# Fp16 parts with power-of-two scales for the experts' products, and unread products in front of TensorE's waits

### Which function is being tuned?

```python
x = x + xattn(layernorm(x), ctx, ctx, mask)      # 16 batches, 100 queries, 361 keys, 16 heads of 16
n = layernorm(layernorm(x)) * norm_g + norm_b    # the routing's tokens
logits = einsum('bnd,esd->bnes', n, layernorm(slot_embeds, slot_g, slot_b) * scale)   # E 16, S 64, D 256
dispatch = softmax(logits, axis=1)               # over tokens
combine = softmax(logits over (e, s))            # over all slots
slots = einsum('bnd,bnes->besd', n, dispatch)
gate = gelu(slots @ Wg + bg)                     # Wg, Wu: 256 x 512 of each expert
up = slots @ Wu + bu
eout = (gate * up) @ Wd + bd                     # Wd: 512 x 256 of each expert
out = x + einsum('bns,bso->bno', combine, eout)
```

### What was edited?

The operands of gate, up and down become fp16 parts instead of fp32r parts, with the same three products for one. So that fp16 can hold them, each expert's weights are scaled by a power of two made from their largest absolute value: VectorE takes maxima along the free axis, SyncE sends them to DRAM and back to all partitions, and a chain of short VectorE instructions (11 for gate and up, 5 for down) makes the scales of the next pair while the present one runs. The scales are undone in the Gelu's `scale`, in the scaled up bias and where the down result gets its bias. The tokens carry a scale too, from the largest norm_g and norm_b. For the first pair the weights of gate, up and down (2 MB and 1 MB) are loaded once more near the end of attention, into tiles that are then free, and their maxima are taken there. The splits of Wd move one or two chunks earlier in a unit, and the split of the second expert's gate and up of the first pair moves from routing's end into the first unit. In the first steps of attention, at both seams and in the first and last steps of routing, TensorE makes products of the identity with itself, 128 columns in float32, that nobody reads, ahead of certain waits.

```diff
+def stay_busy(nc, keep, bank, times):
+
+    for _ in range(times):
+        nc.tensor.matmul(bank[:, 0:P], keep["ident"][:], keep["ident"][:], start=True, stop=True)
...
+            if t == B - 3:
+                load_hidden_bias(sp, a, keep)
+                sp.wait_ge(dev_ready, B)
+                sp.wait_ge(base_ready, 4)
+                for e in range(2):
+                    for i, n in enumerate(("Wg", "Wu")):
+                        half = x_full[:, BH * e + 4 * i:BH * e + 4 * i + 4, :].rearrange("p b d -> p (b d)")
+                        sp.dma_start(half.rearrange("p (c f) -> p c f", c=2), a[n][e].rearrange("(c p) f -> p c f", p=P)).then_inc(first_in[0], 16)
+            if t == B - 2:
+                sp.wait_ge(seT_done, SC // 2)
+                for e in range(2):
+                    sp.dma_start(slot[:, FC * e:FC * e + FC, :], a["Wd"][e].rearrange("(c p) d -> p c d", p=P)).then_inc(first_in[1], 16)
+            if t == B - 1:
+                share_hidden(sp, keep, 0)
+                share_down(sp, keep, 0)
...
+                    dve.wait_ge(keep["bias_in"], 32)
+                    max_hidden_bias(nc, dve, keep, 0)
+                    dve.wait_ge(first_in[0], 64)
+                    for e in range(2):
+                        max_of(nc, keep["max_hidden"][:, e:e + 1], x_full[:, BH * e:BH * e + BH, :].rearrange("p b d -> p (b d)"), keep["hidden_top"])
+                if t == B - 1 and s == AT["att"] + 1:
+                    dve.wait_ge(first_in[1], 32)
+                    for e in range(2):
+                        max_of(nc, keep["max_down"][:, e:e + 1], slot[:, FC * e:FC * e + FC, :].rearrange("p c d -> p (c d)"), keep["down_top"])
+                if t == B - 1 and s == AT["attT_out"] + 1:
+                    hidden_scales(nc, dve, keep, 0)
...
-                    stay_busy(6 if u == 0 else 2)
+                    value_products(6 if u == 0 else 2)
+                if t == 0:
+                    if u == 0:
+                        pe.wait_ge(seT_ready, SC)
+                    stay_busy(nc, keep, out_ps[0], 6 if u == 0 else 2 if u < 2 else 0)
...
+                    if t < 0:
+                        stay_busy(nc, keep, out_ps[0], (8, 2, 4)[t + 3])
                     pe.wait_ge(xl_ready, p + 1)
                     pe.wait_ge(k_lo, 2 * p + 1)
...
+                    if t == B:
+                        stay_busy(nc, keep, proj[0], 8)
                     pe.wait_ge(att_ready, b)
...
-                if t == B - 1:
-                    weights_hi(nc, act, keep, 1, 0)
+                nc.scalar.activation(l_sb[:], logits[0:N, :, :].rearrange("p a b -> p (a b)"), ACT.Copy,
+                                     scale=keep["norm_top"][0:N, 6:7]).then_inc(lcopy_ready, 1)
...
+        def keep_on(t, times):
+
+            if t <= 2 or B - 4 <= t < B - 1:
+                stay_busy(nc, keep, mix_first[0], times)
+            elif t >= B:
+                pe.wait_ge(lcopy_ready, B)
+                stay_busy(nc, keep, logits[:, 1, :], times)
...
+                    if g == 0:
+                        keep_on(t, 3)
                     pe.wait_ge(ecomb_ready, b)
...
-        "wgu_h": [sb(f"wgu_h{e}", [P, 2, 2, F], F32R) for e in range(2)],
-        "wgu_l": [sb(f"wgu_l{e}", [P, 2, 2, F], F32R) for e in range(2)],
+        "wgu_h": [sb(f"wgu_h{e}", [P, 2, 2, F], F16) for e in range(2)],
+        "wgu_l": [sb(f"wgu_l{e}", [P, 2, 2, F], F16) for e in range(2)],
...
 def weights_hi(nc, act, keep, e, pair):
     act.wait_ge(keep["wgu_in"][e], 32 * pair + 32)
-    nc.scalar.activation(keep["wgu_h"][e][:], keep["wgu"][e][:], ACT.Copy).then_inc(keep["wh_ready"][e], 1)
+    act.wait_ge(keep["scale_step"], SCALE_STEPS * pair + W_SCALE_STEP)
+    act.sem_inc(keep["waited"], 1)
+    nc.scalar.activation(keep["wgu_h"][e][:], keep["wgu"][e][:], ACT.Copy,
+                         scale=keep["w_scale"][:, bass.ds(2 * pair + e, 1)]).then_inc(keep["wh_ready"][e], 1)
 
 
 def weights_lo(nc, dve, keep, e, pair):
     dve.wait_ge(keep["wh_ready"][e], pair + 1)
-    nc.vector.tensor_tensor(keep["wgu_l"][e][:], keep["wgu"][e][:], keep["wgu_h"][e][:].bitcast(F32), ALU.subtract).then_inc(keep["wl_ready"][e], 1)
+    dve.sem_inc(keep["waited"], 1)
+    nc.vector.scalar_tensor_tensor(keep["wgu_l"][e][:], keep["wgu"][e][:], keep["w_scale"][:, bass.ds(2 * pair + e, 1)], keep["wgu_h"][e][:],
+                                   ALU.mult, ALU.subtract).then_inc(keep["wl_ready"][e], 1)
...
+def max_gate_up(nc, dve, keep, e, pair):
+
+    dve.wait_ge(keep["wgu_in"][e], 32 * pair + 32)
+    dve.sem_inc(keep["waited"], 1)
+    dve.wait_ge(keep["hidden_moved"], 32 * pair)
+    dve.sem_inc(keep["waited"], 1)
+    max_of(nc, keep["max_hidden"][:, e:e + 1], keep["wgu"][e][:].rearrange("p c i f -> p (c i f)"), keep["hidden_top"])
...
+def share_hidden(eng, keep, pair):
+
+    eng.wait_ge(keep["hidden_top"], 3 * pair + 3)
+    eng.sem_inc(keep["waited"], 1)
+    eng.dma_start(keep["hidden_dram"].rearrange("(p j) -> p j", p=P), keep["max_hidden"][:]).then_inc(keep["hidden_moved"], 16)
+    eng.wait_ge(keep["hidden_moved"], 32 * pair + 16)
+    eng.sem_inc(keep["waited"], 1)
+    eng.dma_start(keep["all_hidden"][:, 0:4 * P], keep["hidden_dram"].partition_broadcast(P)).then_inc(keep["hidden_moved"], 16)
...
+def hidden_scales(nc, dve, keep, pair):
+
+    step, top, bits = keep["scale_step"], keep["top"], keep["exponent"][:]
+    w_scale, un_gate, hid_scale = (keep[n][:, bass.ds(2 * pair, 2)] for n in ("w_scale", "un_gate", "hid_scale"))
+    s_x, inv_x, n256 = (keep["norm_top"][:, i:i + 1] for i in (5, 6, 7))
+    power, over, bound, square, h_power, h_over = (top[:, i:i + 2] for i in (4, 6, 8, 10, 12, 14))
...
+    nc.vector.tensor_reduce(top[:, 0:4], keep["all_hidden"][:].rearrange("q (p j) -> q j p", j=4), AX.X, ALU.max).then_inc(step, 1)
+    made(1)
+    nc.vector.tensor_tensor(power.bitcast(I32), top[:, 0:2].bitcast(I32), bits, ALU.bitwise_and).then_inc(step, 1)
+    nc.vector.scalar_tensor_tensor(bound, top[:, 0:2], n256, top[:, 2:4], ALU.mult, ALU.add).then_inc(step, 1)
+    made(2)
...
+    nc.vector.tensor_scalar(w_scale, over, 2.0 ** (FP16_TOP - 2), None, ALU.mult).then_inc(step, 1)
+    nc.vector.tensor_scalar(un_gate, power, 2.0 ** (1 - FP16_TOP), inv_x, ALU.mult, ALU.mult).then_inc(step, 1)
...
+    nc.vector.scalar_tensor_tensor(hid_scale, h_over, 2.0 ** (FP16_TOP - 2), un_gate, ALU.mult, ALU.mult).then_inc(step, 1)
...
-    wd_h = [sb(f"wd_h{e}", [P, FC, D], F32R) for e in range(2)]
-    wd_l = [sb(f"wd_l{e}", [P, FC, D], F32R) for e in range(2)]
...
+    wd_h = [sb(f"wd_h{e}", [P, FC, D], F16) for e in range(2)]
+    wd_l = [sb(f"wd_l{e}", [P, FC, D], F16) for e in range(2)]
...
-    hid_h, hid_l = sb("hid_h", [P, FC, ROWS], F32R), sb("hid_l", [P, FC, ROWS], F32R)
+    hid_h, hid_l = sb("hid_h", [P, FC, ROWS], F16), sb("hid_l", [P, FC, ROWS], F16)
...
+                    if first and h == 0 and e == 0:
+                        down_scales(nc, dve, keep, 0)
                     for c in range(FC):
 
                         dve.wait_ge(up_done, FC * u + c + 1)
                         dve.wait_ge(gelu_ready, FC * u + c + 1)
-                        nc.vector.scalar_tensor_tensor(gate[c % 2][:], up_ps[c % 2][:], bu_col(bgu, pair, e, c), gate[c % 2][:],
+                        nc.vector.scalar_tensor_tensor(gate[c % 2][:], up_ps[c % 2][:], keep["bu_s"][:, bass.ds(FC * ex + c, 1)], gate[c % 2][:],
                                                        ALU.add, ALU.mult).then_inc(hid_ready, 1)
-                        dve.wait_ge(hidh_ready, FC * u + c + 1)
-                        if not (first and h == 0 and e == 0):
-                            dve.wait_ge(down_done, 2 * u)
-                        nc.vector.tensor_tensor(hid_l[:, c, :], gate[c % 2][:], hid_h[:, c, :].bitcast(F32), ALU.subtract).then_inc(hidl_ready, 1)
-                        if h == 0 and c == 2:
-
-                            dve.wait_ge(wdh_ready[e], pair + 1)
-                            if not first:
-                                dve.wait_ge(down_done, 2 * u - 2)
-                            nc.vector.tensor_tensor(wd_l[e][:], wd[e][:], wd_h[e][:].bitcast(F32), ALU.subtract).then_inc(wdl_ready[e], 1)
                         r = 2 * e + c // 2
                         if c % 2 == 0 and nxt:
                             dve.wait_ge(slots_done, 4 * (hs + 1) + r + 1)
                             slots_lo(hs + 1, 1 - h, r)
                         if c % 2 == 1 and prev:
                             combine_add(hs - 1, 1 - h, r, first)
+                        dve.wait_ge(hidh_ready, FC * u + c + 1)
+                        if not (first and h == 0 and e == 0):
+                            dve.wait_ge(down_done, 2 * u)
+                        dve.sem_inc(waited, 1)
+                        nc.vector.scalar_tensor_tensor(hid_l[:, c, :], gate[c % 2][:], keep["hid_scale"][:, bass.ds(ex, 1)], hid_h[:, c, :],
```

(117 more changed lines are left out.)

269 lines of the change are left out of this document (177 added, 92 removed).

### What did one profiled run look like?

How to read it: one execution, slowest core, us unless ns; L and a number is a source line. 1 busy time by engine, 2 the same in 40 slices (tenths; PEclk the granted TensorE clock), 3 DMA queues, 4 the chain that set the end, 5 groups by cost and what they waited for, 6 DMA issues and landing times.

```text
span 1160.1 us, 22281 instructions
## 1 busy us (share of the span) xinstructions
PE 1064.4 (92%) x7216; PEld 866.5 (75%) x7216; DVE 700.1 (60%) x1247; ACT 575.6 (50%) x1084; POOL 332.3 (29%) x348
## 2 busy tenths in 40 slices
PE   4788989999887887789999999999999999999997
PEld 3566767777653444478888888888888888888885
DVE  4556767777646888444555555655655555556544
ACT  1367768787665787733433343433424334333421
POOL 5258767676674434210010100100100100100000
PEclk8789999999998999789999999999999999999998
DMA  7858777787603544432142232432331331422122
GB/s 198 179 122 152 159 136 168 154 159 157 109 2 110 138 102 110 116 130 65 42 132 76 58 115 77 114 103 68 113 93 41 113 93 41 131 75 56 44 59 82
DMA packets 115080, 121.52 MB, mean 105 GB/s; under 512 B 46632, under 2 KB 105444, under 8 KB 115028
## 3 DMA queue, kind: packets, MB, share of 16 engines
q1 hardware_dynamic: 100908, 79.07, 30.8%
q0 software_dynamic: 10960, 40.67, 11.5%
q10 hardware_dynamic: 3160, 1.11, 0.6%
HBM read 73.87 MB, written 29.93 MB: 89 GB/s over the span
## 4 chain that ended last, share of the span: by engine, by line
PE 55%; DVE 1%; issue 1%; ACT 0%; DVEq 0%; ACTq 0%
PE down L1591 16%; PE gate L1551 15%; PE up L1551 15%; PE mix L1531 5%; PE mix L1524 4%; DVE gate_sb L1442 0%; ACT hid_h L1502 0%; DVE hid_l L1447 0%; DVE wd_l L1453 0%; DVE x L1427 0%; ACT gate_sb L1498 0%; DVE slot_l L1418 0%; DVEq L1645 0%; DVEq L1441 0%; DVEq L1424 0%
## 5 line engine op out<-in xcount | busy, mean ns | idle before, releaser
L1498 ACT ACTIVATE gate_sb<-gate,bgu 128x512 f32<-128x512 f32 x128 | 88.1, 689 | 222.3 <-PE gate L1551 207.7
L402 POOL TENSOR_TENSOR p_l<-p_f,p_h 121x800 f16<-121x800 f32 (+1 forms) x96 | 163.5, 1718 | 76.6 <-ACT p_h L652 75.9
L1502 ACT ACTIVATE hid_h<-gate_sb 128x512 fp32r<-128x512 f32 x128 | 80.9, 632 | 178.0 <-DVE gate_sb L1442 178.0
L1442 DVE SCALAR_TENSOR_TENSOR gate_sb<-up,bgu,gate_sb 128x512 f32<-128x512 f32 x128 | 95.9, 749 | 103.1 <-PE up L1551 101.3
L486 DVE TENSOR_REDUCE head_max<-at_rows 100x2 f32<-100x722 f32 x124 | 112.9, 910 | 70.5 <-PE at_rows L730 68.7
L1591 PE MATMUL down<-wd_h,hid_h 128*128 128x256 f32 x512 | 150.9, 295 | 0.7 <-DVE hid_l L1447 0.7
L1447 DVE TENSOR_TENSOR hid_l<-gate_sb,hid_h 128x512 fp32r<-128x512 f32 x128 | 88.6, 692 | 93.6 <-ACT hid_h L1502 93.6
L1591 PE MATMUL down<-wd_l,hid_h 128*128 128x256 f32 x512 | 145.0, 283 | 0.0
L1591 PE MATMUL down<-wd_h,hid_l 128*128 128x256 f32 x512 | 144.9, 283 | 0.0
L1275 POOL DMA_DIRECT2D wd<-in_Wd x16 | 12.3, 766 | 320.8 <-DVE eo L1465 300.4
L1591 PEld LDWEIGHTS down<-wd_h,hid_h 128*128 128x128 f32 x512 | 98.1, 192 | 3.4 <-issue 1.0
(11 more groups left out here) (167 smaller groups left out, 2269.1 us busy)
## 6 DMA issues: line engine op xcount, KB each, us to landing
eo_pair<-eo SPq DMA_DIRECT2D x128, 128.0 KB, 2.4
k_parts<-kq_n SPq DMA_DIRECT2D x16, 724.0 KB, 3.7
kt<-k_parts SPq DMA_DIRECT2D x32, 362.0 KB
wgu<-in_Wg POOLq DMA_DIRECT2D x16, 512.0 KB, 6.2
wgu<-in_Wu POOLq DMA_DIRECT2D x16, 512.0 KB, 6.9
wd<-in_Wd POOLq DMA_DIRECT2D x16, 512.0 KB, 5.2
combine<-combT SPq DMA_DIRECT2D x16, 400.0 KB, 4.2
dispatch<-dispT SPq DMA_DIRECT2D x16, 400.0 KB
```

The source lines that it names most:

```text
L402: nc.gpsimd.tensor_tensor(p_l[i][0:kn, :, 0:N], p_f[i][0:kn], p_h[i][0:kn, :, 0:N], ALU.subtract).then_inc(p_low, 1)
L1442: nc.vector.scalar_tensor_tensor(gate[c % 2][:], up_ps[c % 2][:], bu_col(bgu, pair, e, c), gate[c % 2][:], ALU.add, ALU.mult).then_inc(hid ...
L1498: nc.scalar.activation(gate[c % 2][:], gate_ps[c % 2][:], ACT.Gelu, bias=bg_col(bgu, pair, e, c)).then_inc(gelu_ready, 1)
L1502: nc.scalar.activation(hid_h[:, c, :], gate[c % 2][:], ACT.Copy).then_inc(hidh_ready, 1)
```

### How long did it take before?

| | us |
|---|---|
| time, median of 3 runs | 1158.82 (1156.41 to 1159.63) |
| the profiled execution's own time | 1161.87 |
| its span in the profile | 1160.1 |
| TensorE matmul busy | 1064.4 (92%) |
| TensorE weight loads busy (beside the matmuls) | 866.5 (75%) |
| VectorE busy | 700.1 (60%) |
| ScalarE busy | 575.6 (50%) |
| GpSimd busy | 332.3 (29%) |
| the chain that ended last: down, gate, up, mix of TensorE | 16%, 15%, 15%, 9% of the span |

### What was expected?

TensorE was taken to bound the experts' phase, more than half of the run. Saving 39 us on products, losing perhaps 2 at units' ends and booking zero to minus 2 elsewhere gave 1121 us, range 1109 to 1133.

### Did it help?

The edit saved 2.5% of the run time.

The changed kernel takes 1127.91 us (median of 4 runs, 1126.46 to 1131.24) against 1158.16 us before in the same comparison: a ratio of 0.9746, 95% interval 0.9726 to 0.9766, or 30.2 us between the medians. In a second comparison it took 1129.49 us (1124.31 to 1130.32) against 1160.61, 0.9714 (0.9692 to 0.9737). The profiled execution took 1127.37 us with a span of 1125.7.

The account below looks back on a forecast made before the run.

Parts of the forecast that it names:

- start-to-start distances count: Experts' phase: TensorE is busy 609.65 of 610 us at full clock, so the distance between matmul starts sets the time.
- a two-byte product of 512 columns, read from attention's end, gives the price of gate and up, and half of it that of down: Experts' products: 0.216 us per gate or up product instead of about 0.23; down 0.108, an estimate, instead of 0.12.
- 39 was predicted: Experts' phase, 1536 products of each kind: gate and up save 21 us, down 18 us, together 39.
- VectorE's longer sequence would hide but for 2 us: Experts' units: VectorE's work grows from 11 to 14 us per unit and hides, with perhaps 2 us lost at units' ends.
- the work taken from routing's end: Routing's end: moving a split out of it saves 2 us or so.
- the unread products and the seams nearly cancel: Outside the experts' products: small clock and split gains against 4 us of maxima and scales and 2 us of outlasted waits.
- The up to 2.7 us that the prediction saw in the first unit's clock: First expert unit: 0.91 of 30 us is granted, so unread products lifting the clock are worth up to 2.7 us.
- the prediction let 4 us show: End of attention: maxima and scale chain, about 10 us of VectorE work, of which 4 us lengthen the run.
- what it booked elsewhere as zero to 2 us gained: Outside the experts' products and units' ends: small effects of either sign, booked at zero to minus 2 us in sum.
- The way in which it could have come out slower: Experts' units: VectorE delays hidden values or weight rests, 1.6 us in each of 32, giving 1171 us; slower: chance 0.05.

### Why was the prediction right, and where its sum was off?

The main cause of the outcome is the type of the experts' operands: fp16 parts shorten the distance between products on the engine that ends the kernel. With gate and up alone put back to fp32r the kernel took 1146.79 us, with down alone put back 1140.45, against 1127.91 with both in fp16 and 1158.16 before. The two give back 18.9 and 12.5 us, together 31.4, beside the 30.2 us between the kernels; each of these times is known to some 3 us.

*That start-to-start distances count.* Right. (A unit is one expert's products for eight batches; there are 32, two for each pair of experts in the pair's first half of the batches and two in its second. Each operand is held as a high part and a rest.) TensorE was busy 609.65 of 610 us before and is busy 568.90 of 570 us now, so each nanosecond of distance shows in the time.

*That a two-byte product of 512 columns, read from attention's end, gives the price of gate and up, and half of it that of down.* Right within 2 ns. Gate and up went from 0.230 to 0.216 us, 48 x 0.014 = 0.67 us of a unit; down from 0.120 to 0.109, 48 x 0.011 = 0.53 us. In 32 units that is 21 + 17 = 38 us, where 39 was predicted. The Trainium skill ("TensorE: Matmul & The Clock Gate", section "Back-to-back issue gap") gives N / 2.4 + 2.5 ns as the isolated gap of a matmul of N columns at full clock, an estimate of 215.8 ns for 512 and 109.2 ns for 256, and 131 ns for 512 columns in a stream of weight loads and matmuls. The trace's fp16 products, each with its own weight load, agree with the first and not with the second: they took 216 and 109 ns.

*That VectorE's longer sequence would hide but for 2 us.* This is the term that was mis-sized: late rests cost about 4 us, and a split of weights on ScalarE, which the sum had not counted at its new place, another 3.3. VectorE's work itself was foreseen well, 14 us in a unit against 424.68 / 570 x 19.25 = 14.3. (The prediction put a unit of before at 19.4 us, and it took 20.32; its sum goes by products and not by this.)

First, each unit waits shortly for its last rest of the hidden values. The first 18 down products need three of the four chunks, the 19th needs the last. The changed kernel's timeline of TensorE there, in a unit of a pair's first half:

```profile
746.55 0.27 PE L1857 MATMUL down<-wd_l,hid_h 128*128 128x256 f16 x1
746.66 0.27 PE L1857 MATMUL down<-wd_h,hid_l 128*128 128x256 f16 x1
746.96 0.27 PE L1857 MATMUL down<-wd_h,hid_h 128*128 128x256 f16 x1
```

The 19th product comes 0.30 us after the 18th instead of 0.11. From the second pair to the last but one this costs 0.19 us in units of a first half and 0.09 in those of a second, 12 x 0.19 + 12 x 0.09 = 3.4 us; most other units lose about 0.07, so that it is some 4 us in all. The chain of the same unit, from the timelines of VectorE and ScalarE: the last chunk's product with up, its high part (ScalarE) and its rest:

```profile
744.25 0.75 DVE L1677 SCALAR_TENSOR_TENSOR gate_sb<-up,bu_s,gate_sb 128x512 f32<-128x512 f32 x1 [0.56 <-PE up L1817]
745.00 0.88 DVE L1659 SCALAR_TENSOR_TENSOR x<-mix,rz,x 100x256 f32<-100x256 f32 x2
745.15 0.72 ACT L1771 ACTIVATE hid_h<-gate_sb,hid_scale 128x512 f16<-128x512 f32 x1 [1.32 <-DVE gate_sb L1677]
746.07 0.75 DVE L1689 SCALAR_TENSOR_TENSOR hid_l<-gate_sb,hid_scale,hid_h 128x512 f16<-128x512 f32 x1 [0.18 <-ACT hid_h L1771]
```

and in the same unit of the kernel before, with TensorE's 19th product:

```profile
758.38 0.74 DVE L1442 SCALAR_TENSOR_TENSOR gate_sb<-up,bgu,gate_sb 128x512 f32<-128x512 f32 x1
759.15 0.63 ACT L1502 ACTIVATE hid_h<-gate_sb 128x512 fp32r<-128x512 f32 x1 [1.53 <-DVE gate_sb L1442]
759.82 0.69 DVE L1447 TENSOR_TENSOR hid_l<-gate_sb,hid_h 128x512 fp32r<-128x512 f32 x1 [0.70 <-ACT hid_h L1502]
760.93 0.28 PE L1591 MATMUL down<-wd_h,hid_h 128*128 128x256 f32 x1
```

From the start of the product to the end of the rest it was 2.13 us (758.38 to 760.51) and is 2.57 (744.25 to 746.82). The 19th product came 0.42 us after the rest's end before and comes 0.14 after it now, where it waits: a slack of some 0.28 us, which a chain 0.44 us longer has used up. In units of a second half the slack was 0.52 us and TensorE has got faster through its 18 products (18 x 0.011 = 0.2 us), so the rest is late there too. Of the 0.44 us the longer instructions are 0.15: ScalarE's high part takes 718 ns instead of 632, VectorE's rest 752 instead of 692. The Trainium skill ("ScalarE: Activation LUTs", section "What ACT_TABLE_LOAD costs") says that each per-partition operand adds about 93 ns to an activation; the trace agrees with 86 ns for the added scale, in the high part and in the Gelu (689 to 774 ns). The other 0.29 are two handovers: the high part starts 0.90 us after the start of the product instead of 0.77, and the rest 0.20 us after the high part's end instead of 0.04. At both the change puts a further semaphore step in front of the instruction, and ahead of the rest it also moves the adding of combined outputs (`x`) on VectorE; no run took any of these away, so the cause of the 0.29 us stays open.

Second, in the first unit alone, the split of the second expert's gate and up weights, moved there from routing's end, sat on ScalarE ahead of the last Gelu. TensorE's waits in the changed kernel from 505 to 530 us (us in total, times, longest):

```profile
PE down L1857 <- DVE hid_l L1689: 2.7, 1, 2.7
```

With that split one chunk later the unit took 19.02 us instead of 22.32 and the kernel 1124.05 us. This 3.3 us was not seen ahead: only the work taken from routing's end was counted, as a gain of 2 us, and not where it went.

The maxima and chains of scales themselves hid but for a tenth of a microsecond at most, though they take about 11 us of VectorE for a pair (maxima of 2.28, 2.28, 1.21, 1.21, 1.07 and 0.41 us, the others short): the last pair, which prepares none, has down stretches of 5.31 us, the pairs before it 5.43 in the first half and 5.33 in the second.

*That the unread products and the seams nearly cancel.* Right for the unread products (of the identity, in front of TensorE's waits): without them the kernel took 1126.42 us, and with the later split and without them 1126.95 in a comparison where the changed kernel took 1129.49. Between 470 and 500 us the granted clock was 0.94 to 1.00 in five traces with them and 0.82 to 0.84 in three without (that of the kernel before among these), but the stretch has waits for other engines (5.2 of the 30 us, for VectorE and GpSimd, without them). In the first steps it was 0.84 to 0.91 with them and 0.68 to 0.84 without. The up to 2.7 us that the prediction saw in the first unit's clock came nearly whole, as 2.4: its gate part had 0.81 granted before and 0.97 now, and shortened by 15.78 - 12.51 = 3.27 us where that of the second unit shortened by 12.98 - 12.15 = 0.83. Whether the unread products did that is open: in the two traces without them the gate part had 0.89 and 1.00.

*The sum.* In the two profiled executions the experts' phase took 660.7 and 627.8 us, 32.9 less: 38 from the products, less 4 for the late rests, less 3.3 for the split in the first unit, and 2.4 for its clock. The medians lie only 30.2 us apart, with an interval from 27 to 32. As far as the traces go, the difference lies ahead of the experts, and its cause is not shown. An estimate: the profiled execution of before was 3.7 us above its median and started the first unit at 499.4 us, that of the changed kernel 0.5 below and at 497.9; if these differences arose ahead of the experts, whose phase took 627.8 and 627.7 us in two executions of the changed kernel, the median executions started it at 495.7 and 498.4, 2.7 us later than before. Such a loss fits the maxima and scales at attention's end, for which the prediction let 4 us show, but no run left them out. The prediction of 1121 us was 7 us too low, of which the split is 3.3 and the late rests 2, and what it booked elsewhere as zero to 2 us gained came out near zero by this estimate (2.4 from the clock, 2.7 lost). The way in which it could have come out slower, 1.6 us of VectorE's sequence exposed in each unit, was of the right kind and an order of magnitude too large: 0.09 to 0.19.

### What carries over to other kernels?

Where TensorE has no gap, read a product's price as the distance between starts, and look in the same trace for a product of the wanted type: six bf16 products elsewhere in this kernel gave the price of 1536 wide fp16 ones, and half of it that of 1536 narrow ones, within 2 ns. When the bounding engine gets faster, compare the length of each chain that feeds it with the slack that it had; here a chain 0.44 us longer met a slack of 0.28 to 0.52 us, and a need up to 0.2 us earlier, and gave back some 4 us in 32 units. Work moved out of a seam has to be followed to its new place in the queue of its engine: 2 us of ScalarE in front of the last Gelu cost 3.3 us.

### What was not expected of the hardware?

Weight loads of fp32r parts took 192 ns and those of fp16 parts 98 ns, beside the matmuls. Row groups of the kernel before and of the changed one, weight loads of one kind of down product:

```profile
L1591 PEld LDWEIGHTS down<-wd_l,hid_h 128*128 128x128 f32 x512 | 98.3, 192 | 0.8
```

```profile
L1857 PEld LDWEIGHTS down<-wd_l,hid_h 128*128 128x128 f16 x512 | 50.3, 98 | 9.1
```

The 94 ns less for each load stand beside only 11 to 14 ns of distance, so at most that much of fp32r's loads was not hidden; whether the loads are what makes the distance is not shown. And the granted clock of the first steps (30 to 60 us) was 0.68, 0.77 and 0.84 in three executions without unread products there, and 0.84 to 0.91 in five with them. One profile of a stretch full of waits says little about what a change will do to its clock.
